# Decoder layer with a gated delta rule: block solves of two sequences side by side, and another order of work in each turn

**Profile.** The page is one execution under the profiler, slowest core; times in us unless marked ns, Lnnn a source line. Parts: engine busy times, 40 slices in busy tenths (PEclk is TensorE's granted clock), DMA queues, the critical chain, the costliest instruction groups (busy, mean ns, idle before and its releaser), DMA issues. The chain is left out here.

```text
span 308.5 us, 8547 instructions; the slowest of 8 cores (302.1 to 308.5 us)
## 1 busy us (share of the span) xinstructions
PE 276.4 (90%) x3112; PEld 224.4 (73%) x3112; DVE 228.1 (74%) x805; ACT 187.1 (61%) x519; POOL 159.8 (52%) x364
## 2 busy tenths in 40 slices
PE   7795888799999999999998999999998598998882
PEld 6685676589768777886896688778866487887761
DVE  0389778866997898889789968997898338524783
ACT  1441393856777676779578766966775518363533
POOL 7036772878097838756773977287657700000000
PEclk9798999959999999999999999999999979999997
DMA  6338004800445072317404330711001000000001
GB/s 150 114 65 279 5 1 99 246 2 0 110 164 165 3 243 85 111 23 255 163 1 147 131 108 0 243 62 44 2 0 48 24 4 3 0 0 2 0 2 34
DMA packets 20137, 24.20 MB, mean 78 GB/s; under 512 B 1696, under 2 KB 15680, under 8 KB 20096
## 3 DMA queue, kind: packets, MB, share of 16 engines
q1 hardware_dynamic: 19504, 23.47, 24.4%
q10 hardware_dynamic: 592, 0.20, 0.3%
HBM read 23.36 MB, written 0.29 MB: 77 GB/s over the span
## 5 line engine op out<-in xcount | busy, mean ns | idle before, releaser
L1034 DVE SCALAR_TENSOR_TENSOR conv<-bank,taps_w,conv 128x254 f32<-128x254 f32 (+2 forms) x192 | 76.8, 468 | 7.8 <-ACT conv L797 7.6
L455 PE MATMUL bank<-xT,w_in 128*128 128x256 f32 x256 | 65.4, 402 | 2.8 <-issue 1.1
L455 PEld LDWEIGHTS bank<-xT,w_in 128*128 128x128 f32 x256 | 48.8, 201 | 10.6 <-issue 4.0
L373 POOL TENSOR_TENSOR own<-AT,half_of 32x256 f32<-32x256 f32 x32 | 28.5, 890 | 47.2 <-issue 39.3
L397 POOL TENSOR_TENSOR inv<-inv,prod 128x120 f32<-128x120 f32 (+14 forms) x120 | 46.3, 386 | 9.4
L394 POOL TENSOR_TENSOR prod<-rowb,inv 128x120 f32<-128x120 f32 (+14 forms) x120 | 38.7, 322 | 17.1 <-POOL inv L397 0.4
L797 ACT ACTIVATE conv<-bank,taps_w 128x256 f32<-128x256 f32 x62 | 25.8, 467 | 19.1 <-PE bank L455 19.1
L640 PE MATMUL bank<-wo,xgT 128*128 128x256 f32 x128 | 30.2, 386 | 2.8 <-ACT xgT L867 2.8
L460 PE MATMUL bank<-w_in,xT 128*128 128x512 f32 x64 | 30.2, 594 | 0.0
L640 PEld LDWEIGHTS bank<-wo,xgT 128*128 128x128 f32 x128 | 23.5, 190 | 7.4 <-ACT xgT L867 4.5
L810 ACT ACTIVATE mixed<-conv 128x512 f32<-128x512 f32 x32 | 20.0, 626 | 8.6 <-DVE conv L1034 8.0
(11 more groups left out here) (200 smaller groups left out, 531.4 us busy)
## 6 DMA issues: line engine op xcount, KB each, us to landing
w_in<-L_attn_W_qkvz SPq DMA_DIRECT2D x16, 512.0 KB, 7.3
w_in<-L_attn_W_qkvz SPq DMA_DIRECT2D x16, 256.0 KB, 5.2
wo<-L_attn_W_out SPq DMA_DIRECT2D x8, 512.0 KB, 4.2
egb<-eg_scratch SPq DMA_DIRECT2D x14, 256.0 KB, 7.6
w2s<-L_ffn_w SPq DMA_DIRECT2D x1, 704.0 KB, 5.6
w1s<-L_ffn_w SPq DMA_DIRECT2D x1, 640.0 KB, 5.4
w3s<-L_ffn_w SPq DMA_DIRECT2D x1, 640.0 KB, 4.9
x_sb<-x SPq DMA_DIRECT2D x1, 256.0 KB, 3.4
```

Of the source, the lines that this page charges most:

```text
L373: last = pool.tensor_tensor(own[rows].rearrange("p h n t -> p h (n t)"), AT[f.par][rows, :, rows], half_of[rows].rearrange("p (a n) t -> p ...
L455: last = nc.tensor.matmul(bank[j % 2][:, i * TOK:(i + 1) * TOK], w_in[f.par][:, k, tile_of(j, i), :], xT[:, k, :], start=(k == 0), stop=(k ...
L1034: dve.scalar_tensor_tensor(out=z[:, seqs, s:T], in0=y[:, seqs, 0:T - s], scalar=taps_w[:, TAPS - 1 - s, ch:ch + 1], in1=z[:, seqs, s:T], o ...
```

**Starting point.**

| | before |
|---|---|
| time, median of 3 (lowest to highest) | 312.52 us (310.46 to 340.37) |
| time of the profiled execution | 310.28 us |
| its span, slowest core (all cores) | 308.5 us (302.1 to 308.5) |
| mean granted TensorE clock of that core | 0.967 |
| TensorE products busy | 276.4 us (90%) |
| TensorE weight loads busy | 224.4 us (73%) |
| VectorE busy | 228.1 us (74%) |
| ScalarE busy | 187.1 us (61%) |
| GpSimd busy | 159.8 us (52%) |
| DMA | 24.20 MB, mean 78 GB/s |

**Task.**

```python
qkvz = x @ W_qkvz;  q, k, v, z = split(qkvz)          # 16 key heads, 32 value heads, 128 wide
q, k, v = silu(causal_conv(q, k, v, 4 taps))
beta = sigmoid(b_gate);  g = -exp(A_log) * softplus(a + dt_bias)
q = l2norm(q) * K ** -0.5;  k = l2norm(k)
def step(S, xs):                                      # 128 steps of each sequence
    q_t, k_t, v_t, g_t, beta_t = xs
    S = S * exp(g_t)
    delta = (v_t - k_t @ S) * beta_t
    S = S + outer(k_t, delta)
    return S, q_t @ S
y = rmsnorm(o * silu(z)) * (1 + norm_weight) @ W_out
x = layernorm(x + y)
x = layernorm(x + cross_attention(x, ctx, mask))
x = layernorm(x + quantised_feed_forward(x, w1, w2, w3))
```

**Modification.** Sequence 1 is laid out with its four 32-token quarters in reverse order (a reversed identity in `eyes`, reversed writes of `mixed`, `AT` and `beta`), so that its blocks lie where sequence 0 has none. x32, merge32, x64 and merge64 then alternate between the two sequences; their number of products is the same, `X32` and `X64` hold two heads in one set of columns, and the evictions are half as wide on all partitions. The copies into `U` and the transposes into `T64` are split by sequence, `silu` of keys and values too, and the key scores of sequence 1.

```diff
+        STEP32 = ((0, 0, 1), (0, 2, 3), (1, 3, 2), (1, 1, 0))
+        STEP64 = ((0, TOP, LOW), (1, LOW, TOP))
+        def x16_bank(b):
+            return bank[1 if b.it == STEPS - 1 else 3]
...
             def x32(b):
-                for i in range(HB):
-                    for q in (0, 2):
+                for g in range(G):
+                    for seq, q, l in STEP32:
+                        rows, low, i = quarter(q), quarter(l), g * NB + seq
...
             def x64(b):
-                for i in range(HB):
-                    last = nc.tensor.matmul(x_bank(b)[LOW, i * 2 * Q:(i + 1) * 2 * Q], AT[b.par][TOP, i, LOW], T64[TOP, i, :],
+                for g in range(G):
+                    for seq, rows, low in STEP64:
+                        i = g * NB + seq
+                        last = nc.tensor.matmul(x_bank(b)[low, g * 2 * Q:(g + 1) * 2 * Q], AT[b.par][rows, i, low], T64[rows, i, :],
...
             def set_u32(b):
-                for q in (0, 2):
-                    last = nc.scalar.activation(U[b.par][rows, :, low], units(bank[7][rows], Q), ACT.Copy)
+                for seq, q, l in STEP32:
+                    last = nc.scalar.activation(of_seq(U[b.par][quarter(q), :, quarter(l)], seq), pairs(bank[7][quarter(q)], Q), ACT.Copy)
             def set_x64(b):
-                dve.tensor_scalar(X64[2 * Q:T], units(x_bank(b)[2 * Q:T], 2 * Q), -1.0, None, ALU.mult).then_inc(xm_done, 1)
+                dve.tensor_scalar(X64[:], pairs(x_bank(b), 2 * Q), -1.0, None, ALU.mult).then_inc(xm_done, 1)
```

More of the change, by code:

```diff
@@ L371, in own_blocks @@
                 for q in range(NQ):
-                    rows = slice(q * Q, (q + 1) * Q)
+                    rows = quarter(q)
                     last = pool.tensor_tensor(own[rows].rearrange("p h n t -> p h (n t)"), AT[f.par][rows, :, rows],
@@ L511, in turn_queries, with values @@
                 last.then_inc(qt_done, 1)
[L513 to L521, removed]
+            def values(f, h):
+                pe.wait_ge(silu_done, NCONV * f.it + 3 + h)
+                pe.wait_ge((at_done, mt_done)[h], f.it + 1)
+                for kb in range(G):
+                    cols = slice(kb * T, (kb + 1) * T)
+                    last = nc.tensor.transpose(bank[2 + h][:, cols], mixed[:, 2 + h, cols], ident[:])
+                last.then_inc(vt_done, 1)
             def x16(b):
@@ L588, in merge64 @@
                 pe.wait_ge(u1_set, b.it + 1)
-                for i in range(HB):
-                    last = nc.tensor.matmul(bank[7][TOP, i * 2 * Q:(i + 1) * 2 * Q], X64[LOW, i, :], U[b.par][LOW, i, LOW],
-                                            start=True, stop=True)
+                if 1 <= b.it < STEPS - 1:
+                    pe.wait_ge(xgt_copied, 2 * b.it)
+                for g in range(G):
+                    for seq, rows, low in STEP64:
+                        last = nc.tensor.matmul(bank[7][rows, g * 2 * Q:(g + 1) * 2 * Q], X64[low, g, :], U[b.par][low, g * NB + seq, low],
+                                                start=True, stop=True)
                 last.then_inc(u_done, 1)
@@ L618, in read_out, with turn_out @@
                             last.then_inc(o_done, 1)
-            def turn_out(f, b, c):
+            def turn_out(f, b, c, n):
                 pe.wait_ge(xg_scaled, c.it + 1)
[L623 to L633, removed]
+                if c.it == STEPS - 2:
+                    pe.wait_ge(*((rhs_done, 2 * STEPS), (wt_copied, 3))[n])
+                elif b is not None:
+                    if n == 1:
+                        pe.wait_ge(u1_set, b.it + 1)
+                    elif f is not None:
+                        pe.wait_ge(qsq_done, f.it + 1)
+                for v in range(VH):
+                    last = nc.tensor.transpose(out_bank(c, n)[:, v * T:(v + 1) * T], xg[:, n, v * P:(v + 1) * P], ident[:])
+                last.then_inc(xgt_done, 1)
             def out_proj(c, n):
@@ L704, in one @@
                     return
-                if b is not None:
-                    x16(b)
+                if f is not None and f.it == 0:
+                    gram(f, 1)
                 if f is not None:
-                    if f.it > 0:
-                        gram(f, 0)
-                    gram(f, 1)
+                    turn_queries(f)
+                    project(f, 3)
                 if b is not None:
@@ L713, in one @@
                 if f is not None:
-                    turn_queries(f)
-                    project(f, 3)
                     project(f, 4)
+                if f is not None and f.it > 0:
+                    gram(f, 1)
                 if b is not None:
                     x32(b)
[L719 to L729, removed]
+                if f is not None and f.it > 0:
+                    values(f, 0)
                 if a is not None:
@@ L732, in one @@
                 if b is not None:
-                    x64(b)
-                if f is not None and f.it == 0:
-                    project(a, 1)
+                    merge32(b)
+                if a is not None:
+                    project(a, 1)
+                if f is not None and f.it == 0:
+                    values(f, 0)
+                if a is not None and a.it == 0:
+                    spread_decays()
+                    gram(a, 0)
+                if c is not None:
+                    turn_out(f, b, c, 0)
+                if b is not None:
+                    x64(b)
+                if c is not None:
+                    turn_out(f, b, c, 1)
+                    out_proj(c, 0)
+                if f is not None and f.it == SUMMED:
+                    sum_over_partitions()
+                if c is not None:
+                    out_proj(c, 1)
+                if a is not None:
+                    project(a, 2)
                 if f is not None:
-                    values(f)
-                if a is not None and a.it != 1:
-                    project(a, 1)
+                    values(f, 1)
                 if b is not None:
                     merge64(b)
+                if a is not None and a.it > 0:
+                    gram(a, 0)
                 if f is not None and a is None:
                     project(f, 5)
[L744 to L748, removed]
                 if b is not None:
@@ L775, in _ @@
             for b in range(NB):
-                for k in range(DC):
-                    last = nc.tensor.matmul(bank[2][:, b * HV:(b + 1) * HV], xT[:, k, b * T:(b + 1) * T],
-                                            wba[:, k, 0:HV], start=(k == 0), stop=(k == DC - 1))
+                for q in range(1 if b == 0 else NQ):
+                    rows, cols = (slice(0, P), slice(0, T)) if b == 0 else (quarter(NQ - 1 - q), slice(T + q * Q, T + (q + 1) * Q))
+                    for k in range(DC):
+                        last = nc.tensor.matmul(bank[2][rows, b * HV:(b + 1) * HV], xT[:, k, cols], wba[:, k, 0:HV],
+                                                start=(k == 0), stop=(k == DC - 1))
             last.then_inc(beta_done, 1)
@@ L809, in silu @@
                         act.wait_ge(vt_done, 2 * (f.it - 1) + j - 1)
-                nc.scalar.activation(mixed[:, j, :], conv[:, j, :], ACT.Silu).then_inc(silu_done, 1)
+                if j == 1:
+                    nc.scalar.activation(mixed[:, j, :], conv[:, j, :], ACT.Silu).then_inc(silu_done, 1)
+                    return
+                to, src = (w[:, j, :].rearrange("p (i b t) -> p b i t", i=KH, b=NB) for w in (mixed, conv))
+                nc.scalar.activation(to[:, 0], src[:, 0], ACT.Silu)
+                to, src = (w[:, 1].rearrange("p i (q t) -> p i q t", t=Q) for w in (to, src))
+                nc.scalar.activation(to[:, :, ::-1, :], src, ACT.Silu).then_inc(silu_done, 1)
             def gate(f, n):
@@ L851, in right_sides @@
                     act.wait_ge(solved, 2 * (f.it - 1))
[L852 to L857, removed]
+                act.wait_ge(vt_done, 2 * f.it + h + 1)
+                for kb in range(G):
+                    last = nc.scalar.activation(rhs[f.par][:, h * G + kb, :], bank[2 + h][:, kb * T:(kb + 1) * T], ACT.Copy,
+                                                scale=root[:, kb:kb + 1])
+                last.then_inc(rhs_done, 1)
             def copy_out(c):
@@ L880, in set_u32 @@
                 act.wait_ge(u_done, 3 * b.it + 2)
-                for q in (0, 2):
-                    rows, low = slice(q * Q, (q + 1) * Q), slice((q + 1) * Q, (q + 2) * Q)
-                    last = nc.scalar.activation(U[b.par][rows, :, low], units(bank[7][rows], Q), ACT.Copy)
+                for seq, q, l in STEP32:
+                    last = nc.scalar.activation(of_seq(U[b.par][quarter(q), :, quarter(l)], seq), pairs(bank[7][quarter(q)], Q), ACT.Copy)
                 last.then_inc(u1_set, 1)
@@ L888, in set_u64 @@
                 act.wait_ge(u_done, 3 * b.it + 3)
```

(119 more changed lines are left out.)

111 lines of the change are left out of this document (60 added, 51 removed).

**Forecast.** The prediction took TensorE to bound the middle turns. Pairing saves 9.6 us, new waiting costs 3.6 and the first two turns save 1.5: 7.5 us off 312, so 304.5 us, range 297 to 312.

**After the run.** Run time went down by 4.9%.

| | before | after |
|---|---|---|
| time, median (lowest to highest), 4 runs each, same chip | 311.49 us (310.14 to 340.37) | 296.43 us (294.44 to 300.48) |
| ratio to before, 95% interval | | 0.951 (0.942 to 0.960) |
| time of the profiled execution | 310.28 us | 300.48 us |
| span of core 3 in it, its granted clock | 305.8 us, 0.973 | 290.2 us, 0.977 |

The kernel is 4.9% faster. The ratio leaves out two slow executions, 340.37 us before and 300.48 us after. The profiled execution after is 4 us above the median because of one core (core 6, 298.7 us; the seven others have 290.2 to 294.8).

The account below looks back on a forecast made before the run.

Parts of the forecast that it names:

- TensorE bounds the middle turns: Middle turns: TensorE busy 27.61 of 28.25 us, so only shorter TensorE work, or less waiting in the first two turns, helps.
- The pairing gives 1.2 us a turn: x32, merge32, x64, merge64: products at different array places overlap, saving 1.2 us a turn, 9.6 us over eight turns.
- The new orders cost 0.6 us a turn: Six middle turns: hops covered by one projection of equal length add 0.6 us of TensorE waiting each, 3.6 us.
- The first two turns save 1.5 us: First two turns: computing key scores a turn earlier removes some of the 3.56 and 2.14 us waits, saving 1.5 us.
- The clock, which I had expected to matter: First two turns: granted clock averages 0.88 in one turn and may stay lower without idle products; no separate size.
- The rival told ahead: VectorE, GpSimd and back: hops lengthen this loop 1.5 us a turn, eating the pairing, 314 us; no separate chance given.

**Why the prediction was wrong.**

The forecast was 304.5 us with a range of 297 to 312; the kernel takes 296.43 us, 0.951 of before. The direction was right, the range missed by half a microsecond, and two steps failed in sign: what the new orders do to a middle turn, and what they do to the first two.

**The main cause of the gain.** The change does two things: it pairs the small block products of the two sequences on different parts of TensorE's array, and it gives every engine a new order of work in each turn. Together they lift two limits that were equally long. In the old orders a turn of 28.1 to 28.2 us was held by TensorE (27.61 us of work and its waits for the output's norm and copy). It was held as well, with 0.04 us of slack, by a loop of VectorE and GpSimd, 28.14 us long: VectorE's transpose `T16`, then, by its place in VectorE's order and not by need, the tap sums (2.4 us), the next step's key norms and `AT` (its scores of keys with keys), then own blocks and the inverse `V` on GpSimd, and the next `T16`, for which x16 on TensorE waits (x16 is the product that opens a step's growing).

The pairing alone, in the old orders, cut TensorE's work to 26.31 us but made the loop 0.5 us longer, and the kernel took 314.9 us for 310.0, with turns of 28.65. Some 3.4 us of that are a stall of TensorE that it had besides; without it nothing would have been gained either. With 1.9 us of GpSimd's work moved out of the loop it took 306.6 us, with turns of 27.41. The same move without the pairing gave 311.1 for 309.7, nothing. The new orders in the paired layout, with the products clustered by sequence, took 301.8, and both together 296.4. The new orders in the old layout were not run, so how the gain would split from that side is open.

The new orders compute the key products and norms of a step in the turn before, so that `AT` follows `T16` at once and the tap sums come behind it. From `T16` to the own blocks it is 2.4 us (125.88 to 128.24 on core 0) where it was 6.2, `V` is ready at 148.41, and the next transpose runs at 152.24: 3.8 us of slack where there was none. With the products paired, the new orders take a turn from 28.65 to 25.99 us.

**TensorE bounds the middle turns** (forecast from 27.61 of 28.25 us busy). True, but not the whole: that no engine waits for a loop does not say that it has slack. The instruction to look at was the transpose of `V` on VectorE, whose input was ready 0.04 us before it ran (131.26 and 131.30 on core 0).

**The pairing gives 1.2 us a turn.** The mechanism was right, and the size nearly, once the turn was free to shrink: it gave 1.4. x32 went from 0.69 to 0.45 us and x64 from 1.14 to 0.68, and merge32 and merge64 did the same. The Trainium skill's page "TensorE: Matmul & The Clock Gate" says in Part 3, on packing small matmuls, that products at different 32x32 tiles run concurrently; the trace agrees, with 32 records of 32x32 in 0.45 us spread over four quarters against 0.60 with two at a time, and 16 records of 64x64 in 0.68 us alternating against 0.96 us in clusters, though their order by itself was worth only 0.8 us a turn.

**The new orders cost 0.6 us a turn.** This is the step that failed, in sign. They removed all waiting of the middle turns (0.46 us of standing still before, none after, 25.99 of 25.99 us busy) and took the loop off the path as well. I had compared each hop's length with the projection that covers it and taken near equality for loss; each hop in fact just fitted. One of these joints was tested: with the two output transposes together again the kernel took 300.2 us. Where 0.6 us a turn were forecast from both parts, the middle turns gave 2.1 (median of the cores; 2.5 on core 3, which had stalls before).

**The first two turns save 1.5 us.** Wrong in sign too: they got 1.5 us longer on core 3 (read-out of turn 1 at 73.91 for 72.45 us), 2.2 in the median of the cores. The wait of 3.56 us in turn 0 became 3.81. The one ahead of merge32 went, but others came (1.54, 1.30, 2.07, 1.35 us), and TensorE stood still for 14.2 us where it had for 11.7. VectorE is busy for 11.9 of 14 us there; that it sets the pace is likely and was not tested. The clock, which I had expected to matter, did not: idle products took the granted clock of turn 1 from 0.88 to 1.00 on the three cores where it was low, and the kernel took 295.5 us, the same within the interval.

**Not in the forecast:** turn 7, the last one ahead of the drain, got 3.3 us shorter on core 3 and the drain 1.4 (2.2 to 3.8 and 0 to 1.8 by core). The forecast had put both at nothing beyond the pairing. Turn 7 shows the loop in the open, and did so in the trace of before. Its timelines of VectorE and TensorE, core 3 before:

```profile
243.83 0.45 DVE L1105 STREAM_TRANSPOSE T<-V 128x256 f32<-128x256 f32 x1 [4.59 <-POOL V L402]
```

```profile
244.33 0.72 PE L534 MATMUL bank<-T,AT 32*32 32x16 f32 x64 [3.14 <-DVE T L1105]
```

With no next step to project, VectorE stands for 4.59 us until GpSimd has `V`, and TensorE for 3.14. After the change the same transpose waits 1.31 us and TensorE doesn't wait at x16. This row was the hint that I passed over.

**The rival told ahead,** that the new orders lengthen a loop through VectorE and GpSimd by 1.5 us a turn and the time ends at 314 us, named the right loop. That the pairing in the old orders measured 314.9 us is luck: there the loop grew by 0.5 us a turn, by the pairing, and most of the rest was a stall. The new orders shorten, not lengthen, the part from `T16` to the own blocks from 6.2 to 2.4 us and take the loop off the path.

**What to carry to other kernels.**

An engine that is busy for 98% of a turn may share the limit with a loop through others that shows no wait. Follow one value around the turn, from its use back to its use a turn earlier, and add the legs. An engine's order closes a loop as well as data does: here a transpose, 2.4 us of tap sums and the key norms stood ahead of `AT` only by their place in VectorE's order. GpSimd, busy for 19.6 of 28.65 us, was on such a loop all the same. Where two limits are equal, taking away one alone gains nothing or loses, so try an order change and a work change together and apart before either is dropped. A last turn with less work on the other engines may show such a loop as a wait. The Trainium skill's page "Perfetto Trace Analysis" says under Optimization Strategies to work on the engines that block the matmul engine when it idles; the runs agree: the move of 1.9 us of GpSimd's work took 1.2 to 1.3 us off a turn in which TensorE waited for it, and only 0.1 us off one in which it didn't.

**What the runs showed of the hardware.**

- 16 records of 64x64 products took 0.68 us where they alternate between the two halves of the array, 0.96 where eight of one half follow eight of the other, and 1.14 before, where all lay on one half. The last difference was not explained.
- With the pairing in the old orders TensorE stood for 1.1 to 4.1 us on every core in merge16, with no releaser, while the DMA engines were busy at 0.90 (core 3, 165 to 168 us). In the other kernels such waits were 0 to 2.7 us a core, mostly at other products. No run tested what causes them.
- A pause of GpSimd of about 2 us came in the middle turns of the old orders at one instruction of the inverse: with the pairing 2.35 us for a 128x32 product that takes 0.25, before it 2.25 us for a 128x24 one that takes 0.23. There it was on the loop. In the new orders 0.9 us of it fell in the inverse (1.20 us for a 128x80 product that takes 0.34) and 1.9 us behind `V`, off the loop (3.21 us for four copies that take 1.32). No run tested its cause.
